# Convolution, Silu and block solve in smaller steps, and a z projection at another place

## The edit

Each convolution step of 1024 columns on VectorE, and its Silu on ScalarE, becomes two steps of 512 columns. The second transposes of K wait for both halves, the first for one; the transposes V.0 and V.1 wait for the first half of v1 only. VectorE's step D is cut in two: D.0 goes up to blocks of 8, D.1 takes the last doubling and WH. Between the halves of v1 stands Ba.4 (which computes R), between D.0 and D.1 stands Bc.4 (state update and output sum of chunk 4). Z.2 moves on TensorE from behind Bc.4 to behind Ba.4, on ScalarE from behind V.2 to ahead of the Silu of v1.

```diff
@@ -74,21 +74,22 @@
 ORDER = {
     "pe":
         "Ba.0 P.k Bb.0 P.q Bc.0 Ba.1 R.0 R.1 Bb.1 Z.0 Bc.1 P.v0 Ba.2 S.q K.0 K.1 Bb.2 Z.1 Bc.2 KK.0 Ba.3 KK.1 KK.2 "
-        "Bb.3 KK.3 Bc.3 P.v1 Ba.4 V.0 V.1 Bb.4 V.2 Bc.4 Z.2 V.3 Ba.5 O.0 Bb.5 Z.3 Bc.5 O.1 Ba.6 Bb.6 X.1.0 Bc.6 "
+        "Bb.3 KK.3 Bc.3 P.v1 Ba.4 Z.2 V.0 V.1 Bb.4 V.2 Bc.4 V.3 Ba.5 O.0 Bb.5 Z.3 Bc.5 O.1 Ba.6 Bb.6 X.1.0 Bc.6 "
         "X.1.1 Ba.7 M.1.0 Y.0.1 Bb.7 X.2.0 M.1.1 Bc.7 Y.0.0 X.2.1 M.2.0 O.2 O.3 X.3.0 M.2.1 Y.1.1 X.3.1 M.3.0 Y.1.0 "
         "M.3.1",
     "act":
-        "gates Ba.0 P.k Bb.0 P.q conv.k Bc.0 Ba.1 R.0 R.1 Bb.1 Z.0 conv.q decay P.v0 Ba.2 K.0 K.1 Bb.2 conv.v0 Bc.1 "
-        "Z.1 Ba.3 KK.0 Bb.3 KK.1 Bc.2 P.v1 KK.2 Bc.3 conv.v1 Ba.4 V.0 V.1 Bb.4 V.2 Z.2 D V.3 Ba.5 Bc.4 Bb.5 KK.3 "
-        "O.0 Bc.5 Ba.6 Bb.6 X.1.0 O.1 Bc.6 Z.3 Ba.7 X.1.1 M.1.0 Bb.7 X.2.0 M.1.1 Bc.7 M.2.0 X.2.1 O.2 O.3 X.3.0 "
-        "M.2.1 X.3.1 M.3.0 M.3.1",
+        "gates Ba.0 P.k Bb.0 P.q conv.k.0 conv.k.1 Bc.0 Ba.1 R.0 R.1 Bb.1 Z.0 conv.q.0 conv.q.1 decay P.v0 Ba.2 K.0 "
+        "K.1 Bb.2 conv.v0.0 conv.v0.1 Bc.1 Z.1 Ba.3 KK.0 Bb.3 KK.1 Bc.2 P.v1 KK.2 Bc.3 Z.2 conv.v1.0 Ba.4 V.0 V.1 "
+        "conv.v1.1 Bb.4 V.2 D V.3 Ba.5 Bc.4 Bb.5 KK.3 O.0 Bc.5 Ba.6 Bb.6 X.1.0 O.1 Bc.6 Z.3 Ba.7 X.1.1 M.1.0 Bb.7 "
+        "X.2.0 M.1.1 Bc.7 M.2.0 X.2.1 O.2 O.3 X.3.0 M.2.1 X.3.1 M.3.0 M.3.1",
     "dve":
-        "Ba.0 decay conv.k Bc.0 Ba.1 conv.q Be.0 Bc.1 norm_k Ba.2 conv.v0 cols Bc.2 KK.0 Ba.3 KK.1 S.q KK.2 KK.3 "
-        "Be.1 Be.2 Bc.3 conv.v1 Ba.4 D Bc.4 Ba.5 Be.3 Be.4 Bc.5 Ba.6 X.1.0 Bc.6 Ba.7 X.1.1 Be.5 M.1.0 X.2.0 Be.6 "
-        "Bc.7 M.1.1 Y.0.0 Y.0.1 Be.7 X.2.1 M.2.0 X.3.0 M.2.1 Y.1.1 X.3.1 Y.1.0",
+        "Ba.0 decay conv.k.0 conv.k.1 Bc.0 Ba.1 conv.q.0 conv.q.1 Be.0 Bc.1 norm_k Ba.2 conv.v0.0 conv.v0.1 cols "
+        "Bc.2 KK.0 Ba.3 KK.1 S.q KK.2 KK.3 Be.1 Be.2 Bc.3 conv.v1.0 Ba.4 conv.v1.1 D.0 Bc.4 D.1 Ba.5 Be.3 Be.4 Bc.5 "
+        "Ba.6 X.1.0 Bc.6 Ba.7 X.1.1 Be.5 M.1.0 X.2.0 Be.6 Bc.7 M.1.1 Y.0.0 Y.0.1 Be.7 X.2.1 M.2.0 X.3.0 M.2.1 Y.1.1 "
+        "X.3.1 Y.1.0",
     "pool":
-        "Bc.0 norm_k Bc.1 KK.0 Bc.2 zero.0 I.0 cols KK.1 KK.2 Bc.3 zero.1 Bc.4 I.1 KK.3 X.1.0 Bc.5 Bc.6 X.1.1 "
-        "X.2.0 Bc.7 X.2.1 X.3.0 X.3.1",
+        "Bc.0 norm_k Bc.1 KK.0 Bc.2 zero.0 I.0 cols KK.1 KK.2 Bc.3 zero.1 Bc.4 I.1 KK.3 X.1.0 Bc.5 Bc.6 X.1.1 X.2.0 "
+        "Bc.7 X.2.1 X.3.0 X.3.1",
 }
 
 
...
                     elif kind == "R":
                         ps, done = fill(h, s)
-                        pe.wait_ge(s_silu2, h.A(4, 1))
+                        pe.wait_ge(s_silu2, h.A(8, 1 + s[1]))
...
                     elif kind == "V":
                         ps, done = fill(h, s)
-                        pe.wait_ge(s_silu2, h.A(4, 4))
+                        pe.wait_ge(s_silu2, h.A(8, 7 + s[1] // 2))
...
-                            act.wait_ge(s_conv, h.A(16, 4 * i - 4))
+                            act.wait_ge(s_conv, h.A(32, 8 * i - 8))
...
                     elif kind == "conv":
                         i = TILES.index(s[1])
-                        act.wait_ge(s_conv, h.A(16, 4 * i + 4))
+                        hf = s[2]
+                        act.wait_ge(s_conv, h.A(32, 8 * i + 4 * hf + 4))
                         t = {"k": qk[a][:, 1, :], "q": qk[a][:, 0, :], "v0": vT[:, 0, :], "v1": vT[:, 1, :]}[s[1]]
-                        nc.scalar.activation(t, t, ACT.Silu).then_inc(s_silu2, 1)
-                        if i == 1:
+                        th = t[:, hf * BLK:(hf + 1) * BLK]
+                        nc.scalar.activation(th, th, ACT.Silu).then_inc(s_silu2, 1)
+                        if i == 1 and hf == 1:
                             if h.later:
                                 act.wait_ge(half_done["pe"], h.before())
-                            act.wait_ge(s_silu2, h.A(4, 2))
+                            act.wait_ge(s_silu2, h.A(8, 4))
                             nc.scalar.activation(sqr[1], t, ACT.Square).then_inc(s_sqr, 1)
...
@@ -1048,22 +1051,23 @@
                     kind, a, b = s[0], h.pa, h.pb
                     if kind == "conv":
                         i = TILES.index(s[1])
-                        for hf in range(2):
-                            written(h, ("P", s[1], hf))
+                        hf = s[2]
+                        written(h, ("P", s[1], hf))
                         t = {"k": qk[a][:, 1, :], "q": qk[a][:, 0, :], "v0": vT[:, 0, :], "v1": vT[:, 1, :]}[s[1]]
                         w = cw[a][:, TILE_COL[s[1]], :]
-                        if i == 0:
+                        t, at = t[:, hf * BLK:(hf + 1) * BLK], hf * BLK
+                        if i == 0 and hf == 0:
                             dve.wait_ge(ld_w[a], h.loads_a(32))
                             if h.later:
                                 dve.wait_ge(half_done["pe"], h.before())
-                        if i == 2 and h.later:
+                        if i == 2 and hf == 0 and h.later:
                             dve.wait_ge(s_ttf, h.A(2, 0))
-                        v.tensor_scalar(t, raw[i % 2][:, TAPS - 1:TAPS - 1 + SEQ], w[:, TAPS - 1:TAPS], None,
+                        v.tensor_scalar(t, raw[i % 2][:, at + TAPS - 1:at + TAPS - 1 + BLK], w[:, TAPS - 1:TAPS], None,
                                         ALU.mult).then_inc(s_conv, 1)
                         for j in range(1, TAPS):
-                            dve.wait_ge(s_conv, h.A(16, 4 * i + j))
-                            k = TAPS - 1 - j
-                            v.scalar_tensor_tensor(t, raw[i % 2][:, k:k + SEQ], w[:, k:k + 1], t, ALU.mult,
+                            dve.wait_ge(s_conv, h.A(32, 8 * i + 4 * hf + j))
+                            k = at + TAPS - 1 - j
+                            v.scalar_tensor_tensor(t, raw[i % 2][:, k:k + BLK], w[:, k - at:k - at + 1], t, ALU.mult,
                                                    ALU.add).then_inc(s_conv, 1)
...
                     elif kind == "D":
-                        dve.wait_ge(s_nblk, h.A(16, 16))
-                        if h.later:
-                            dve.wait_ge(s_tst, h.A(16, 0))
-                            dve.wait_ge(s_ttst, h.A(16, 0))
-                        v.tensor_scalar(NB[:], NB[:], 1.0 / C_T, None, ALU.mult).then_inc(s_solve, 1)
...
+                        if s[1] == 0:
+                            dve.wait_ge(s_nblk, h.A(16, 16))
+                            if h.later:
+                                dve.wait_ge(s_tst, h.A(16, 0))
+                                dve.wait_ge(s_ttst, h.A(16, 0))
+                            v.tensor_scalar(NB[:], NB[:], 1.0 / C_T, None, ALU.mult).then_inc(s_solve, 1)
+                            dve.wait_ge(s_solve, 1 + h.A(SOLVE, 1))
...
-                        for e in (4, 8):
...
+                        n = 7 if s[1] == 0 else 14
+                        for e in ((4, 8)[s[1]],):
...
-                        dve.wait_ge(s_solve, 1 + h.A(SOLVE, SOLVE))
-                        w3 = W[:].rearrange("p (r c) -> p r c", c=BS)
-                        v.tensor_scalar(WH[:, 0, 0], w3, C_T, None, ALU.mult).then_inc(s_wh, 1)
-                        dve.wait_ge(s_wh, h.A(2, 1))
-                        v.scalar_tensor_tensor(WH[:, 0, 1], w3, C_T, WH[:, 0, 0], ALU.mult,
-                                               ALU.subtract).then_inc(s_wh, 1)
+                        if s[1] == 1:
+                            dve.wait_ge(s_solve, 1 + h.A(SOLVE, SOLVE))
+                            w3 = W[:].rearrange("p (r c) -> p r c", c=BS)
+                            v.tensor_scalar(WH[:, 0, 0], w3, C_T, None, ALU.mult).then_inc(s_wh, 1)
+                            dve.wait_ge(s_wh, h.A(2, 1))
+                            v.scalar_tensor_tensor(WH[:, 0, 1], w3, C_T, WH[:, 0, 0], ALU.mult,
+                                                   ALU.subtract).then_inc(s_wh, 1)
...
-                        pool.wait_ge(s_conv, h.A(16, 16))
+                        pool.wait_ge(s_conv, h.A(32, 32))
```

More of the change, by code:

```diff
@@ L127, in steps @@
             first = [s for s in found if s[0] not in ("gates", "decay")]
-            at = first.index(("conv", "q")) + 1
+            at = first.index(("conv", "q", 1)) + 1
             return first[:at] + [s for s in found if s[0] in ("gates", "decay")] + first[at:]
@@ L1026, in step @@
                         if i == 2:
-                            for f in h.latest([("Y", 0, 1)], own=s):
+                            for f in h.latest([("Y", 0, 0), ("Y", 0, 1)], own=s):
                                 act.wait_ge(full[h.bank(f)], h.nth(f))
@@ L1138, in step @@
-                        low = square(W, 3 * BS, four, (1, 2))
-                        v.tensor_tensor(low, low, pr8, ALU.add).then_inc(s_solve, 1)
-                        n = 7
-                        for e in (4, 8):
+                        if s[1] == 0:
[5 more added lines that the diff above has]
+                            dve.wait_ge(s_solve, 1 + h.A(SOLVE, 1))
```

(19 more changed lines are left out.)

## The program it belongs to

```python
xc = jnp.swapaxes(qkv, 1, 2)
yc = jax.lax.conv_general_dilated(xc, conv_w[:, None, :], (1,), [(K - 1, 0)], feature_group_count=conv_dim)  # K = 4
qkv = jax.nn.silu(jnp.swapaxes(yc, 1, 2))
...
M = jnp.where(stril, jnp.einsum('bhncd,bhnmd->bhncm', k_beta, k) * decay, 0.0)
T = jax.scipy.linalg.solve_triangular(eye + M, jnp.broadcast_to(eye, M.shape), lower=True)
...
def step(state, inp):
    q_i, k_i, v_i, g_i, dec_i, kcd_i = inp
    attn = jnp.einsum('bhcd,bhed->bhce', q_i, k_i) * dec_i
    v_new = v_i - jnp.einsum('bhcd,bhde->bhce', kcd_i, state)
    out_i = jnp.einsum('bhcd,bhde->bhce', q_i * jnp.exp(g_i)[..., None], state) + jnp.einsum('bhce,bhed->bhcd', attn, v_new)
    g_last = g_i[..., -1]
    state = state * jnp.exp(g_last)[..., None, None] + jnp.einsum('bhcd,bhce->bhde', k_i * jnp.exp(g_last[..., None] - g_i)[..., None], v_new)
    return (state, out_i)
...
h = norm_w * h * jax.nn.silu(z.astype(jnp.float32))
out = jnp.einsum('bsf,df->bsd', h.reshape(Bq, Sq, HV * HD), W_out)
```

## Baseline

| | |
|---|---|
| time, median of 3 runs | 3391.27 us (3388.83 to 3392.9) |
| profiled execution: its time, its span | 3395.71 us, 3393.9 us |
| mean granted TensorE clock | 0.929 of full speed |
| TensorE matmul busy | 2832.7 us, 83% |
| VectorE busy | 2383.1 us, 70% |
| ScalarE busy | 1901.8 us, 56% |
| GpSimd busy | 1227.4 us, 36% |
| TensorE waits for the transposes of V, sum | 179.1 us |
| TensorE waits for the state update, sum | 160.5 us |

### One profiled run, no edit

The page is one execution under the profiler, slowest core; times in us unless marked ns, Lnnn a source line. Parts: engine busy times, 40 slices in busy tenths (PEclk is TensorE's granted clock), DMA queues, the critical chain, the costliest instruction groups (busy, mean ns, idle before and its releaser), DMA issues. The chain is left out here.

```text
span 3393.9 us, 66800 instructions
## 1 busy us (share of the span) xinstructions
PE 2832.7 (83%) x22030; PEld 1986.1 (59%) x22030; DVE 2383.1 (70%) x5182; ACT 1901.8 (56%) x4545; POOL 1227.4 (36%) x1544
## 2 busy tenths in 40 slices
PE   5588888888888888888888888888888888889999
PEld 4356666666665666666666656666666666654443
DVE  3577777777777777777777777777777777743222
ACT  1366666666665666666666666666666666631110
POOL 0234444344444444444443444444444444410000
PEclk6689999999999999999999999999999999989999
DMA  2221111221112222111211111211111221110000
GB/s 59 64 46 34 45 45 43 47 46 44 39 42 48 47 46 47 42 39 47 46 46 46 34 44 45 46 46 43 40 43 47 47 47 40 46 68 0 7 6 13
DMA packets 462797, 141.83 MB, mean 42 GB/s; under 512 B 360138, under 2 KB 443338, under 8 KB 457701
## 3 DMA queue, kind: packets, MB, share of 16 engines
q1 hardware_dynamic: 462436, 137.37, 17.1%
HBM read 92.48 MB, written 44.83 MB: 40 GB/s over the span
## 5 line engine op out<-in xcount | busy, mean ns | idle before, releaser
L730 PE MATMUL pp<-hT,wq 128*128 128x512 f32 x1024 | 480.4, 608 | 21.8 <-DVE XI L1255 14.6
L1327 POOL TENSOR_SCALAR ff<-oss,rq 128x2 f32<-128x2 f32 x256 | 107.4, 420 | 816.0 <-ACT t L1014 804.3
L1305 POOL TENSOR_TENSOR XI<-raw,XI 128x512 f16<-128x512 f32 x192 | 222.5, 1159 | 321.0 <-ACT XI L970 318.5
L827 PE MATMUL bk<-S,qk 128*128 128x256 f32 x512 | 179.8, 434 | 173.3 <-DVE S L1205 160.5
L730 PEld LDWEIGHTS pp<-hT,wq 128*128 128x128 f32 x1024 | 188.0, 194 | 230.8 <-issue 173.6
L1226 DVE SCALAR_TENSOR_TENSOR on<-o,ff,zs 128x128 f32<-128x128 f32 x512 | 200.1, 436 | 142.5 <-POOL ff L1333 120.2
L907 ACT ACTIVATE raw<-pp 128x512 f32<-128x512 f32 x256 | 148.8, 594 | 269.5 <-PE pp L730 269.1
L761 PE MATMUL pp<-identity,stash 128*128 128x128 f32 x512 | 114.4, 384 | 179.1 <-ACT stash L912 179.1
L859 PE MATMUL pp<-wz,hT 128*128 128x256 f32 x1024 | 252.8, 391 | 0.0
L1066 DVE SCALAR_TENSOR_TENSOR qk<-raw,cw,qk 128x1024 f32<-128x1024 f32 x192 | 246.7, 1285 | 6.8
L1066 DVE SCALAR_TENSOR_TENSOR stash<-raw,cw,stash 128x1024 f32<-128x1024 f32 x192 | 246.7, 1285 | 6.8
(11 more groups left out here) (205 smaller groups left out, 7035.8 us busy)
## 6 DMA issues: line engine op xcount, KB each, us to landing
stash<-gate_rows SPq DMA_DIRECT2D x32, 1024.0 KB, 5.2
n_rows<-stash SPq DMA_DIRECT2D x128, 256.0 KB, 2.2
wq<-in_wqkv SPq DMA_DIRECT2D x32, 512.0 KB, 3.3
wz<-in_wz SPq DMA_DIRECT2D x32, 256.0 KB, 3.6
wo<-in_wo SPq DMA_DIRECT2D x32, 256.0 KB, 4.2
block_inverses<-WH SPq DMA_DIRECT2D x64, 128.0 KB, 1.8
NB<-n_rows SPq DMA_DIRECT2D x32, 128.0 KB, 3.1
Tw<-block_inverses SPq DMA_DIRECT2D x256, 16.0 KB, 2.8
```

What stands on the lines that cost most here:

```text
L730: last = mm(ps[:], wq[a][:, kt, co:co + HD], hT[:, kt, at:at + BLK], start=(kt == 0), stop=(kt == KT - 1))
L827: mm(bk[:, 0:256], qk[b][:, 1, c * CH:(c + 1) * CH], S[:], start=True, stop=True).then_inc(s_afull, 1)
L1305: g_.tensor_tensor(blocks(XI[l - 1], size, 0, 1, 0), XF[g].rearrange("p u (q e) -> p u q e", e=size), blocks(XI[l - 1], size, 0, 0, 0), AL ...
```

## A guess before measuring

VectorE's fixed order up to the end of WH was taken as the bound. 0.3 + 0.4 - 0.55 + 0.9, about +1.0 us per half, times 32 is +32 us: 3423 us, range 3378 to 3442.

## Measured

The edit cost 2.3% of the run time.

The changed kernel takes 3470.54 us (median; 3466.47 to 3471.87) against 3391.89 us of the kernel before, run beside it: a ratio of 1.0231, 95% interval 1.0214 to 1.0249. It is 78.6 us slower, 2.46 us for each of the 32 halves. The forecast of slower was right; 3423 us, and a range that ended at 3442 us, were too low.

A forecast was written before the change was run, and what follows sets the result against it.

The forecast's parts named there:

- What bounds the stretch: Middle of the span: VectorE's fixed order up to the end of WH; TensorE's 4 to 5 us gain at chunk 5 isn't kept.
- The cost of a split: VectorE's convolutions: multiply-add 1.31 us over 1024 columns, about 0.69 over 512, so two halves cost about 0.4 us more per tile.
- The slack ahead of v1: VectorE before the convolution of v1: splits of k, q and v0 leave an estimated 0.3 us of delay after slack.
- its wait of 0.55 us: VectorE at the convolution of v1: the wait for the second eviction goes, taking 0.55 us off each half.
- The split of v1: VectorE's convolution of v1: doing it in two halves adds 0.4 us per half of the kernel.
- Bc.4 inside the solve: VectorE ahead of WH: state update and output sum, 0.60 and 0.41 us, overlap a little and add 0.9 us.
- The sum: VectorE's chain to the end of WH: 0.3 + 0.4 - 0.55 + 0.9, about +1.0 us per half, +32 us over 32 halves.
- The other side: From chunk 5 on: the earlier start shortens the recurrence, 1.3 us per half reach the levels X, 3350 us; faster by over 0.2%: 0.18.

## Afterwards

### Why the direction was right and the size wrong

The main cause of the 78.6 us is the part of VectorE's instruction time that doesn't shrink with the columns, paid once more by each split of k, q and v0: 0.89 us per tile, on the engine whose order sets the end of each half. With all four splits and nothing else of the change the kernel took 3474.47 us, as much as the changed kernel (3470.54 us). With the whole change but k, q and v0 unsplit it took 3400.97 us. Added to the rest of the change, these three splits are thus worth 1.84 of the 2.31 per cent. With Silu in halves and the convolutions whole it took 3389.47 us, as before, so ScalarE's additional instructions aren't the cause.

Point by point:

- **What bounds the stretch.** The prediction said that VectorE's fixed order does, up to the end of WH, and that TensorE's gain ahead of chunk 5 is not kept. This held. The end of WH moved by 2.83 us per half, X.1.0 (the first join of the block inverses on TensorE) by 2.75 us, the half by 2.60 us, while TensorE's wait for the Silu of v1 fell from 179.1 to 86.1 us. TensorE reached chunk 5 only 2.4 us earlier (54.5 to 52.1 us after the decay's start, means over 30 halves), where the prediction had 4 to 5 us, as the splits had delayed the solve by 2.37 us. Its product with R of chunk 5 came 1.4 us later (55.9 to 57.3 us), since VectorE computes R behind WH. The gain turned into waits for R (9.7 to 117.6 us) and for the state (160.5 to 181.8 us). The end of WH isn't the only bound, though: with the solve back in one piece and the rest of the change kept it came as in the changed kernel (56.78 and 56.74 us), and the half was 0.98 us longer.
- **The cost of a split: the step that failed.** The prediction took 0.69 us for a multiply-add over 512 columns and so 0.4 us per tile. The only row of 0.69 us among those read ahead of it is of a plain tensor-tensor product, not of this operation. The multiply-add takes 752 ns over 512 columns and 1285 ns over 1024, the first product 481 and 747 ns; a tile lasts 5.52 us instead of 4.63 us, 0.89 us more.
- **The slack ahead of v1: mis-sized with it.** The prediction let the splits of k, q and v0 leave 0.3 us of delay at the convolution of v1. KK.0 comes 2.09 us later, and v1 starts 1.48 us later although its wait of 0.55 us is gone: about 2.0 us are left of 2.7. With those three tiles whole it starts 0.74 us earlier than before. This is the largest miss of a term, about 1.7 us per half. At the prediction's own 0.4 us per tile the three cost 1.2 us, so it counted on 0.9 us of slack; there were 0.64 us (3 x 0.89 less 2.03). So 1.47 us of the miss come from the price of a split and 0.26 us from the slack.
- **The split of v1.** Predicted +0.4 us, measured 0.89 us (5.15 to 6.04 us from the start of v1 to the solve).
- **Bc.4 inside the solve.** Predicted +0.9 us for the two operations ahead of WH; from the solve to the end of WH it is 8.77 instead of 8.31 us, +0.46. The operations are there at 0.60 and 0.41 us, but the first large product of the solve takes 1111 ns instead of 1531 ns in the mean. With the four splits and nothing else it takes 1524 ns, so this comes with the new place and not with the splits. What goes with it in the traces is GpSimd's pair of products over 512 columns. In the kernel before, VectorE's product starts 0.58 us after that pair and takes 1.49 us; with the solve in one piece and the rest of the change it starts 0.25 us after it and takes 1.78 us; in the changed kernel 0.98 us after it, and 1.08 us. So it ends 2.0 to 2.1 us after the pair's start each time. With the solve cut and nothing split it begins when the pair is over and takes 1.02 us, and the pair 2.30 us instead of 3.1 us. With Bc.4 ahead of it VectorE's product begins later against the pair. No run takes GpSimd's products away, so this is read from the traces and not shown by an experiment.
- **The sum.** 1.48 + 0.89 + 0.46 = 2.83 us at the end of WH, where the prediction had 1.0 us (its four terms give 1.05). The price of a split, at four tiles, makes 1.96 us of the difference, the slack 0.26 us, and the cheaper Bc.4 takes 0.44 us off it.
- **The other side.** The prediction's way to a faster kernel was that chunk 5 starts earlier and the levels X with it. It didn't occur: chunk 5 starts earlier but X.1.0 comes later. ScalarE's copy of WH, which waited 4.6 us in all before, waits 209.2 us for VectorE.

What the prediction didn't see is that the parts lean on each other. With the solve cut and z moved but nothing split, the kernel took 3451.81 us, since VectorE waits in the middle of the solve for a product that hangs on the Silu of all of v1 (waits of the state update for that product: 93.1 us in all, 22.9 before). With v1 split as well it took 3400.97 us and that wait is 26.3 us. With everything but the cut of the solve it took 3498.83 us. Beside the cut solve the split of v1 is worth its price; the splits of k, q and v0 are not. None of these kernels is faster than the kernel before.

The Trainium skill, VectorE: DVE Perf Modes, section on the TRN2 errata, says that an operation from SBUF pays a fixed cost per instruction that a large tile pays once and many small tiles pay each time, and advises at least 512 elements. The trace agrees on the first: 533 ns for 512 columns more, 1.04 ns each, leave an estimated 219 ns of the 752 ns that don't depend on the columns. On the advice the measurement decides: at 512 columns that part is still 29 per cent of the instruction, and on a chain with little slack the four splits alone cost 2.6 per cent of the kernel.

### What to carry to other kernels

Split a step only where a consumer waits for its first part, and set what that consumer gains against the price on the engine that does the step. The split of v1 had such a consumer once Bc.4 stood inside the solve; those of k, q and v0 paid 0.89 us each on the engine that sets the pace and brought nothing that the end of the half shows. Take the price of a narrower instruction from rows of the same operation, at two widths if there are two, and count it at every place in the chain, not only where the split is meant to help. When an engine with a fixed order is given a step earlier, ask whether its input is there by then: 1.91 us of standing still in a chain cost more than the wait that was taken from TensorE.

### What the runs showed of the hardware

- Increments of 2 instead of 1 on the semaphores of VectorE's convolution and ScalarE's Silu came with a table load behind ScalarE's wait (156.9 us of waits ahead of 64 loads, 1.2 us before). With nothing split and the solve and z as changed the kernel took 3575.12 us with increments of 2 and 3451.81 us with increments of 1; with v1 alone split 3486.56 and 3400.97 us. A tile of whole convolution also lasts 4.83 us instead of 4.63 us (1762.77 to 1767.60 us in the kernel with v1 alone split). Which of the two increments does which wasn't taken apart. The Trainium skill, ScalarE: Activation LUTs, section on what ACT_TABLE_LOAD costs, gives about 1283 ns for a load; the 64 loads here have a mean of 1283 ns.
- With the solve in one piece, TensorE's granted clock was 1.00 (2.4 GHz) in the stretch ahead of a wait of 5.89 us and 0.50 (1.2 GHz) in the 3.5 us behind it, and the products took 1.22 and 1.06 us instead of 0.70 and 0.59 us. The changed kernel has the same in a smaller form: behind its wait of 3.74 us for R the clock was 0.50 for 4.8 us, and Z.3 took 3.78 us where Z.2 had taken 1.89 us. A wait that is moved and grows can so cost TensorE more than its own length.
- VectorE's product of 128x512 took 1.02 us where GpSimd did no product beside it, and up to 1.78 us where it started 0.25 us after GpSimd's pair of 128x512 products.
